# Second maps of two edge networks as 64-row products on alternating row groups

## The chip, the cores and the metric

The kernel runs on one core of a Trainium2 chip. A core has TensorE (matrix products; "PE" in the profile, its weight loads "PEld"), VectorE (DVE), ScalarE (ACT), GpSimd (POOL) and SyncE (SP), with SBUF as working memory and PSUM as the memory that products are written to. The engines run their own instruction streams and wait for each other on semaphores. The metric is the device time of one execution in microseconds, the median over runs.

## The reference

Four graph-network layers follow each other, with a layer norm after each: 50,000 nodes of 160 features (64 scalars and 32 vectors of three components) and 50,000 edges, sorted by destination. The change touches the edge networks of layers 0 and 2. Both turn each edge's scalars into 64 hidden values and these into one weight for each channel of a message:

```python
# layer 0: edge_scalars 64 wide, w 224 wide
hid = jax.nn.silu(edge_scalars @ fc_w1 * _inv(R))
w = hid @ fc_w2 * _inv(FC_HID)
w1, w2, w3, w4, w5 = jnp.split(w, [64, 128, 160, 192], axis=-1)
m_s1 = w1 * es * e0
m_s2 = w4 * jnp.einsum('eci,ei->ec', ev, e1) * _inv(3)
m_v1 = (w2 * es)[:, :, None] * e1[:, None, :]
...
agg_s = jax.ops.segment_sum(mid_s, edge_dst, num_segments=n) * inv_nn
# layer 2: edge_scalars 16 wide, w 192 wide
h = jax.nn.silu(edge_scalars @ (Wfc1 / jnp.sqrt(jnp.float32(FC_IN))))
w = h @ (Wfc2 / jnp.sqrt(jnp.float32(FC_H)))
```

The messages are multiplied by a linear map and summed by destination node. The kernel maps each edge's message first and sums the mapped messages.

## The kernel before

The work of each layer is one pass over the edges and one over the nodes, all engines meeting at a barrier between passes. A pass takes 98 steps of 512 rows, and a step has four tiles of 128 edges. `edges_conv` is the edge pass of layer 0 (called with `cross=True`, messages of three blocks of 128 columns, weights 224 wide) and of layer 2 (`cross=False`, two blocks, weights 192 wide).

For each engine, `rolled` writes out a list of stages, each with a lag in steps, in the order given. That order is fixed by hand, and no planner changes it. On TensorE a step s is:

- `hidden` (L641) of step s: one product of a 128-row stationary weight, which holds fc1 twice, in opposite corners, with 256 columns of features. Edges of tiles 0 and 1 give rows 0 to 63 of `hid_ps`, those of tiles 2 and 3 give rows 64 to 127. ScalarE puts it through silu into `hid` (L701).
- `weights` (L650) of step s-1: four products, one for each tile. Its stationary operand is a 128x128 slice of `hid`, the moving one fc2. Since only half of the slice's rows belong to the tile, fc2 stands twice in the weight tile `w`, once in rows 0 to 63 and once, in other columns, in rows 64 to 127, and the other half of either copy is zero. They write `w_ps`, which has 1 KB per tile and so two tiles in each 2 KB bank.
- `map_and_sum` of step s-2, for tiles k = 0 to 3: `turn` (L658) transposes a tile's message, ScalarE copies it to `turned` (L713, `take`), `linear` (L665) maps it into `m_ps`, and `sums` (L673) adds up the mapped messages of the step before that. The order of one step is turn 0, a wait for VectorE's `combined`, turn 1, sums 0, linear 0, turn 2, sums 1, linear 1, and so on.

VectorE makes the messages of step s-1 out of `w_ps` and the gathered node rows (L528, nine operations in layer 2 and thirteen in layer 0, the first writing `l_tp_ws`), and then, of step s-2, the selection matrix (L400) and `combine` (L756, L759: `l_e_s`, `l_mapped`), which reads what the four `linear` left, after ScalarE's `take_scalars` (L728). GpSimd gathers node rows by four indirect DMAs a step (L380) into two buffers, after the messages that read the same buffer are done.

A float32 product is two records in the trace, each with a weight load, so the four products of `weights` are x8.

Of the kernel before, what the change touches and what calls it, by code (L numbers as in the profile page):

```python
# [25 lines left out]
P = 128  # L26
SUB = 4
STEP = P * SUB
NS, NV = 64, 32
# [19 lines left out]
def reach(eng, sem, count):  # L49

    if isinstance(count, int) and count <= 0:
        return
    eng.wait_ge(sem, count)


def reach_gate(eng, sem, count, gate):

    if isinstance(count, int) and count <= 0:
        return
    eng.wait_ge(sem, count)  # L60
    eng.sem_inc(gate, 1)


def dma_count(t, p, each, period=2):

    if isinstance(t, int):
        return each * (t // period + 1) if t >= 0 else 0
    return (t - p) * (each // period) + each


def rolled(eng, steps, stages, period=2):

    deep = max(sum(stage[1:]) for stage in stages)
    head = max(deep + 1, period)
    while (steps - head) % period:
        head += 1

    def one(s, k, base):  # L80
        for f, lag, *also in stages:
            t = s + k - lag
            if isinstance(t, int) and not 0 <= t < steps + sum(also):
                continue
            f(t, (base + k - lag) % period)

    for s in range(head):
        one(0, s, 0)
    with eng.Fori(head, steps - period + 1, period) as i:
        for k in range(period):  # L90
            one(i, k, head)
    for s in range(deep):
        one(steps, s, steps)


def present(t, steps):

    return not isinstance(t, int) or 0 <= t < steps
# [18 lines left out]
def weight_tile(pr, ctx, sig, name, cols, parts):  # L117

    tile = ctx.enter_context(pr.nc.sbuf_tensor(name, [P, cols], F32))

    def zero(pool):
        pool.memset(tile[:, :], 0.0).then_inc(sig["weights_zeroed"], 1)

    def load(sp):
        sp.wait_ge(sig["weights_zeroed"], 1)
        for r, c, ap, _ in parts:
            sp.dma_start(tile[r:r + ap.shape[0], c:c + ap.shape[1]], ap).then_inc(sig["weights_loaded"], 16)

    def scale(dve):
        dve.wait_ge(sig["weights_loaded"], 16 * len(parts))  # L130
        for r, c, ap, factor in parts:
            part = tile[r:r + ap.shape[0], c:c + ap.shape[1]]
            dve.tensor_scalar(part, part, float(factor), None, ALU.mult).then_inc(sig["weights_ready"], 1)

    return tile, zero, load, scale, len(parts)
# [429 lines left out]
def edges_conv(pr, name, into, fc1, fc2, hidden_in, edge_features, cross, s_parts, v_map, v_factors, n_s, s_columns, v_col):  # L565
# [6 lines left out]
    n_w = fc2.shape[1]  # L572
    with ExitStack() as ctx:
# [8 lines left out]
        hid = [sb(f"hid{p}", [P, half]) for p in range(2)]  # L582
# [2 lines left out]
        mapped = [sb(f"mapped{p}", [P, SUB, width]) for p in range(2)]  # L585
        hid_ps, w_ps, m_ps = ps("hid_ps", [P, 512]), ps("w_ps", [P, SUB, 256]), ps("m_ps", [P, SUB, 256])
        turn_ps = [ps(f"turn_ps{k}", [P, 4 * P]) for k in range(2)]
        c_fc1, c_fc2, c_m = 0, P, P + 2 * n_w

        x_col, e_col = n_s, n_s + 96  # L590
        f_s, f_v, f_x = v_factors
# [3 lines left out]
        else:  # L595
# [3 lines left out]
            cuts = (0, n_s + NV, n_s + P)  # L599
        w, w_zero, w_load, w_scale, w_n = weight_tile(pr, ctx, sig, f"{name}_w", c_m + n_s + P, [  # L600
            (0, c_fc1, fc1, hidden_in ** -0.5), (second, c_fc1 + NS, fc1, hidden_in ** -0.5),
            (0, c_fc2, fc2, NS ** -0.5), (NS, c_fc2 + n_w, fc2, NS ** -0.5)]
            + [(r, c_m + c, ap, f) for r, c, ap, f in s_parts] + v_parts)
        block = ctx.enter_context(nc.Block())

        @block.sync
        def _(sp):
            w_load(sp)
            sp.wait_ge(sig["constants_set"], 8)

            def load(t, p):

                reach(sp, sig["hidden"], t - 1)
                sp.dma_start(feat[p][0:second + hidden_in, :], edge_features[:, bass.ds(t * half, half)]).then_inc(
                    sig[f"feat_loaded{p}"], 16)

            rolled(sp, T, [(lambda t, p: ec.load_index(sp, t, p), 0), (lambda t, p: load(t, p % 2), 1),
                           (lambda t, p: ec.load_dst(sp, t, p % 2), 2), (lambda t, p: ec.store(sp, t, p % 2), 5)], 4)
            ec.load_firsts(sp)
# [13 lines left out]
        @block.tensor  # L633
        def _(pe):
            pe.wait_ge(sig["weights_ready"], w_n)

            def hidden(t, p):
                reach(pe, sig[f"feat_loaded{p}"], dma_count(t, p, 16))

                reach_gate(pe, sig["silu_done"], t, sig["pe_gate"])  # L640
                pe.matmul(hid_ps[:, 0:half], w[:, c_fc1:c_fc1 + P], feat[p][:, :], start=True, stop=True).then_inc(  # L641
                    sig["hidden"], 1)

            def weights(t, p):
                reach(pe, sig["silu_done"], t + 1)

                reach(pe, sig["messages"], t)
                for j in range(SUB):
                    c, of_half = j % 2 * P, c_fc2 + j // 2 * n_w
                    mm = pe.matmul(w_ps[:, j, 0:n_w], hid[p][:, c:c + P], w[:, of_half:of_half + n_w], start=True, stop=True)  # L650
                mm.then_inc(sig["weights"], 1)

            def turn(t, p, k):
                j = SUB - 1 - k

                reach(pe, sig["turn_taken"], SUB * t + k - 1)
                for q in range(tp.blocks):
                    mm = pe.transpose(turn_ps[k % 2][:, q * P:(q + 1) * P], tp.msg[p][:, j, q * P:(q + 1) * P], pr.ident[:, :])  # L658
                mm.then_inc(sig["turned"], 1)

            def linear(t, p, k):
                j = SUB - 1 - k
                reach(pe, sig["turn_taken"], SUB * t + k + 1)
                for q in range(tp.blocks):
                    mm = pe.matmul(m_ps[:, j, cuts[q]:cuts[q + 1]], turned[k % 2][:, q * P:(q + 1) * P],  # L665
                                   w[:, c_m + cuts[q]:c_m + cuts[q + 1]], start=True, stop=True)
                mm.then_inc(sig["linear"], 1)

            def sums(t, p, k):
                j = SUB - 1 - k  # L670

                reach(pe, sig["out_ready"], SUB * t + k)
                pe.matmul(ec.o_ps[k % 2][:, 0:width], ec.sel[p][:, j, :], mapped[p][:, j, :], start=True, stop=True).then_inc(  # L673
                    sig["summed"], 1)

            def map_and_sum(t, p):

                maps, summing = present(t, T), present(t - 1, T)
                if maps:
                    reach(pe, sig["messages"], t + 1)  # L680
                    turn(t, p, 0)

                reach(pe, sig["combined"], t)
                reach(pe, sig["sel_made"], t)
                for k in range(SUB):
                    if maps and k + 1 < SUB:
                        turn(t, p, k + 1)
                    if summing:
                        sums(t - 1, 1 - p, k)
                    if maps:  # L690
                        linear(t, p, k)

            rolled(pe, T, [(hidden, 0), (weights, 1), (map_and_sum, 2, 1)])
            ec.join(pe, m_ps)

# [1421 lines left out]
def build(nc, d, out, T):  # L2117
    with ExitStack() as ctx:
# [11 lines left out]
                   for k, width in enumerate((192, D, D + 2, D + HEADS))]  # L2130
# [11 lines left out]
        k_s, k_v = 0.25 * 96 ** -0.5, 0.25 * 128 ** -0.5  # L2142
        l2s, l2v = d["L0_gnn_lin2_ws"], d["L0_gnn_lin2_wv"]
        edges_conv(pr, "l0", pr.sums[0], d["L0_gnn_fc_w1"], d["L0_gnn_fc_w2"], NS, d["edge_attr_64_halves"], True,
                   [(0, 0, l2s[0:NS, :], k_s), (NS, 0, l2s[NS:96, :], k_s * r3)],
                   l2v, (k_v, k_v, k_v * r2), 96, [(0, 96, 0)], 96)
# [4 lines left out]
        wa, ws, wv = d["L2_gnn_Wa"], d["L2_gnn_Wl2_s"], d["L2_gnn_Wl2_v"]  # L2151

        edges_conv(pr, "l2", pr.sums[2], d["L2_gnn_Wfc1"], d["L2_gnn_Wfc2"], 16, d["edge_attr_16_halves"], False,
                   [(0, 0, wa[0:NS, :], k_m), (NS, 0, wa[NS:96, :], k_m * r3), (0, 1, ws[0:NS, :], k_m),
                    (NS, 1, ws[NS:96, :], k_m * r3)],
# [89 lines left out]
```

## Time and profile before

| | us |
|---|---|
| runs of the kernel before, median of 3 | 6887.14 (6856.0 to 6908.47) |
| the profiled execution, its own time | 6886.36 |
| its span, first to last instruction | 6884.6 |
| mean granted TensorE clock over the span | 0.828 of full |
| edge pass of layer 0 | about 600 to 1340 |
| edge pass of layer 2 | about 3278 to 3905 |

A timeline row gives the start in us from the span's start, the stretch from the first start to the last end of the instructions merged in it, the engine, the line, what is written and read, the shape, and in brackets how long the engine had been idle and who ended that. The ends of matrix products are modelled; their starts are recorded. A granted clock of 1.00 is TensorE's upper level of 2.4 GHz, and 0.5 its lower level of 1.2 GHz.

### The profile page before, as it was taken

Reading aid. Unit: us, or ns where it says so; the run is one execution under the profiler, and the core shown is the slowest. Engines: PE = TensorE matmul, PEld = TensorE weight load, DVE = VectorE, ACT = ScalarE, POOL = GpSimd, SP = SyncE. Lnnn points to the kernel's source line nnn. Section 1 sums busy time; section 2 is a strip of 40 time slices with the busy share of each in tenths; the row PEclk is TensorE's granted clock in tenths of the full one; section 3 lists DMA queues with packets and bytes.
Section 4 is the critical chain, followed back from the end, with each engine's and each line's share of the span. In section 5 each row is a group of like instructions: output and inputs, shape, how many; then the busy total and the mean of one; then the engine's idle time right before and its main releaser. Section 6 shows DMA issues by size and latency. Waiting matters only on the chain. (4 is left out here: it accounts for less than half of the span.)

```text
span 6884.6 us, 142378 instructions
## 1 busy us (share of the span) xinstructions
PE 5237.4 (76%) x33666; PEld 4871.9 (71%) x33666; DVE 5031.1 (73%) x17401; ACT 3595.1 (52%) x9222; POOL 4023.8 (58%) x4009
## 2 busy tenths in 40 slices
PE   3445999844458887999999666648888888886777
PEld 3445999834447776999888655548888888885776
DVE  2114888679977664776677599968888888886787
ACT  0002555468864445998455389953444444443555
POOL 5765555477756665776666466645454445442776
PEclk6557999955579998999999889877788888887777
DMA  7774555478865554887555489952232232232666
GB/s 141 124 128 112 150 150 150 124 209 233 234 167 150 150 149 129 230 229 204 146 160 153 115 245 266 264 167 77 77 79 78 78 78 78 77 78 61 184 194 179
DMA packets 835187, 1031.91 MB, mean 150 GB/s; under 512 B 239251, under 2 KB 544036, under 8 KB 834990
## 3 DMA queue, kind: packets, MB, share of 16 engines
q1 hardware_dynamic: 637454, 700.88, 36.0%
q0 software_dynamic: 183552, 298.16, 18.5%
q10 hardware_dynamic: 14112, 32.12, 1.6%
q8 instruction: 23, 0.38, 0.0%
q14 instruction: 46, 0.38, 0.0%
HBM read 632.17 MB, written 398.48 MB: 150 GB/s over the span
## 5 line engine op out<-in xcount | busy, mean ns | idle before, releaser
L475 POOL DMA_INDIRECT n_s_rows<-sums,n_s_idx x1568 | 1594.2, 1017 | 667.1 <-issue 450.9
L380 POOL DMA_INDIRECT l_e_g<-table_a,l_e_gidx x1176 | 1170.9, 996 | 1269.4 <-DVE l_rows L1985 600.1
L1893 ACT ACTIVATE l_turned<-l_turn_ps 128x384 f32<-128x384 f32 x784 | 365.7, 490 | 819.1 <-PE l_turn_ps L1793 817.7
L410 ACT ACTIVATE l_e_out<-l_e_sums 128x192 f32<-128x192 f32 (+3 forms) x1568 | 479.3, 312 | 411.7 <-PE l_e_sums L848 147.9
L1793 PE MATMUL l_turn_ps<-ident,l_msg 128*128 128x128 f32 x2352 | 435.7, 316 | 209.3 <-DVE l_msg L2009 203.3
L665 PEld LDWEIGHTS l_m_ps<-l_w,l_turned 128*128 128x128 f32 x3920 | 521.8, 191 | 51.9 <-ACT l_turned L713 48.9
L713 ACT ACTIVATE l_turned<-l_turn_ps 128x384 f32<-128x384 f32 (+1 forms) x784 | 322.9, 436 | 447.8 <-PE l_turn_ps L658 446.8
L665 PE MATMUL l_m_ps<-l_w,l_turned 128*128 128x96 f32 (+2 forms) x3920 | 553.7, 272 | 3.1 <-ACT l_turned L713 0.9
L380 POOL DMA_INDIRECT l_e_g<-table_x,l_e_gidx x392 | 394.6, 1007 | 230.9 <-DMA l_e_gidx<-in_edge_index 124.4
L380 POOL DMA_INDIRECT l_e_g<-table_c,l_e_gidx x392 | 433.4, 1106 | 131.2 <-issue 130.9
L1793 PEld LDWEIGHTS l_turn_ps<-ident,l_msg 128*128 128x128 f32 x2352 | 338.6, 178 | 219.3 <-issue 203.2
L1087 PE MATMUL n_acc_a<-n_w,n_xa 128*128 128x160 f32 x784 | 226.8, 465 | 330.3 <-DMA n_xb<-in_xT_narrow 325.4
L211 POOL DMA_INDIRECT first<-first_rows,first_idx x392 | 381.7, 974 | 150.4 <-issue 138.8
L1087 PEld LDWEIGHTS n_acc_a<-n_w,n_xa 128*128 128x128 f32 x784 | 191.9, 310 | 355.5 <-issue 355.5
L267 PE MATMUL p_acc_a<-p_w,p_xa 128*128 128x128 f32 x784 | 196.9, 431 | 310.1 <-DMA p_xb<-in_xT_narrow 303.6
L267 PEld LDWEIGHTS p_acc_a<-p_w,p_xa 128*128 128x128 f32 x784 | 172.1, 324 | 333.0 <-issue 332.7
L673 PE MATMUL l_e_sums<-l_mapped,l_e_sel 128*128 128x192 f32 (+1 forms) x1568 | 390.0, 330 | 5.9 <-DVE l_mapped L759 3.5
L317 DVE TENSOR_TENSOR p_h<-p_acc_a,attr 128x512 f32<-128x512 f32 x98 | 67.8, 691 | 419.8 <-PE p_acc_b L268 245.0
L1819 PE MATMUL l_wh_ps<-l_w,l_turned 128*128 128x64 f32 x1568 | 342.4, 360 | 0.0
L987 ACT ACTIVATE n_x<-n_z,n_norm_bias,n_norm_scale 128x160 f32<-128x160 f32 x784 | 341.4, 509 | 0.3 <-DVE n_norm_bias L980 0.3
L1025 PE MATMUL n_f<-n_w,n_turn_wide 128*128 128x192 f32 x784 | 237.3, 390 | 130.1 <-ACT n_turn_last L1018 130.1
L701 ACT ACT_TABLE_LOAD x2 | 2.6, 1283 | 622.1 <-PE l_hid_ps L641 622.1
(280 smaller groups left out, 17066.8 us busy)
## 6 DMA issues: line engine op xcount, KB each, us to landing
l_e_drow<-in_dst_rows SPq DMA_DIRECT2D x392, 257.0 KB, 3.8
table_x<-n_x SPq DMA_DIRECT2D x196, 320.0 KB
n_x<-table_x SPq DMA_DIRECT2D x196, 320.0 KB
table_a<-n_f SPq DMA_DIRECT2D x196, 320.0 KB
sums<-l_e_out SPq DMA_DIRECT2D x98, 384.0 KB
sums<-l_e_out SPq DMA_DIRECT2D x98, 328.0 KB
sums<-l_e_out SPq DMA_DIRECT2D x98, 324.0 KB
table_a<-p_h ACTq DMA_DIRECT2D x98, 320.0 KB
```

Source lines behind the costliest of these rows:

```text
L211: pool.indirect_dma_start(out=pr.first, out_offset=bass.IndirectOffsetOnAxis(ap=first_idx[p][:, k:k + 1], axis=0), in_=first_rows[p][:, k: ...
L267: pe.matmul(acc_a[p][:, j, :], xa[p][:, j * P:(j + 1) * P], w[:, 0:P], start=True, stop=True)
L380: pool.indirect_dma_start(out=self.rows_in[k][p][:, j, 0:D], out_offset=None, in_=table, in_offset=bass.IndirectOffsetOnAxis(ap=self.gathe ...
L410: act.activation(self.out[p][:, j, 0:self.width], self.o_ps[k % 2][:, 0:self.width], ACT.Copy).then_inc(self.sig["out_ready"], 1)
L475: pool.indirect_dma_start(out=self.rows[p][:, j, :], out_offset=None, in_=self.sums, in_offset=bass.IndirectOffsetOnAxis(ap=self.idx[p][:, ...
L665: mm = pe.matmul(m_ps[:, j, cuts[q]:cuts[q + 1]], turned[k % 2][:, q * P:(q + 1) * P], w[:, c_m + cuts[q]:c_m + cuts[q + 1]], start=True, ...
L673: pe.matmul(ec.o_ps[k % 2][:, 0:width], ec.sel[p][:, j, :], mapped[p][:, j, :], start=True, stop=True).then_inc(sig["summed"], 1)
L987: ins = act.activation(out[:, j, :], z[:, j, :], ACT.Identity, bias=self.bias[q][:, j:j + 1], scale=self.scale[q][:, j:j + 1])
L1087: pe.matmul(acc_a[p][:, j, 0:D], xa[p][:, j * P:(j + 1) * P], w[:, 0:D], start=True, stop=True)
L1793: mm = pe.transpose(turn_ps[k % 2][:, q * P:(q + 1) * P], msg[:, j, q * P:(q + 1) * P], pr.ident[:, :])
L1819: mm = pe.matmul(wh_ps[:, j, NS * (1 + q):NS * (2 + q)], m[:, (1 + q) * P:(2 + q) * P], w[:, c_hv + NS * q:c_hv + NS * (1 + q)], start=Tru ...
L1893: act.activation(turned[k % 2][:, :], turn_ps[k % 2][:, 0:3 * P], ACT.Copy).then_inc(sig["turn_taken"], 1)
```

## The change

fc2 now stands once in each half of the rows, in the same columns of `w` (rows 0 to 63 and rows 64 to 127), so `w` loses 224 or 192 columns. Each product of `weights` reads the 64 rows of `hid` and of `w` that belong to its tile: tiles 0 and 1 use row group 0 to 63, tiles 2 and 3 row group 64 to 127. The order of the four is 0, 2, 1, 3, so that neighbours differ in row group and in the PSUM bank written. All other products stay on 128 rows. Nothing else moves on any engine; the zeroing of `w` (L122) shrinks with it.

```diff
-        c_fc1, c_fc2, c_m = 0, P, P + 2 * n_w
+        c_fc1, c_fc2, c_m = 0, P, P + n_w
...
             (0, c_fc1, fc1, hidden_in ** -0.5), (second, c_fc1 + NS, fc1, hidden_in ** -0.5),
-            (0, c_fc2, fc2, NS ** -0.5), (NS, c_fc2 + n_w, fc2, NS ** -0.5)]
+            (0, c_fc2, fc2, NS ** -0.5), (NS, c_fc2, fc2, NS ** -0.5)]
...
                 reach(pe, sig["messages"], t)
-                for j in range(SUB):
-                    c, of_half = j % 2 * P, c_fc2 + j // 2 * n_w
-                    mm = pe.matmul(w_ps[:, j, 0:n_w], hid[p][:, c:c + P], w[:, of_half:of_half + n_w], start=True, stop=True)
+                for j in (0, 2, 1, 3):
+                    c, of_half = j % 2 * P, slice(j // 2 * NS, j // 2 * NS + NS)
+                    mm = pe.matmul(w_ps[:, j, 0:n_w], hid[p][of_half, c:c + P], w[of_half, c_fc2:c_fc2 + n_w], start=True, stop=True)
                 mm.then_inc(sig["weights"], 1)
```

## Rows read from the trace of the kernel before

**Rows 1.** The page: busy us and share of span, instructions.

```profile
PE 5237.4 (76%) x33666; PEld 4871.9 (71%) x33666; DVE 5031.1 (73%) x17401; ACT 3595.1 (52%) x9222; POOL 4023.8 (58%) x4009
```

**Rows 2.** Busy time by stretch (start:end, length, engines, PEclk, DMA share, GB/s): two edge passes.

```profile
600.00:1340.00 740.00, 732.25 (x5243) 691.45 (x5243) 625.42 (x1565) 388.37 (x1067) 400.31 (x391) 0.99 0.50 147
3278.00:3905.00 627.00, 603.28 (x4116) 541.68 (x4116) 454.85 (x1179) 316.87 (x1078) 386.03 (x392) 0.99 0.54 152
```

**Rows 3.** Timeline of PE, part of a layer 0 step.

```profile
1106.96 0.65 PE L641 MATMUL l_hid_ps<-l_feat,l_w 128*128 128x256 f32 x2
1107.45 1.68 PE L650 MATMUL l_w_ps<-l_w,l_hid 128*128 128x224 f32 x8
1108.96 0.82 PE L658 MATMUL l_turn_ps<-ident,l_tp_msg 128*128 128x128 f32 x6
1109.62 0.49 PE L673 MATMUL l_e_sums<-l_mapped,l_e_sel 128*128 128x192 f32 x2
```

**Rows 4.** Timeline of PEld, the weight loads of the same stretch.

```profile
1108.77 0.77 PEld L658 LDWEIGHTS l_turn_ps<-ident,l_tp_msg 128*128 128x128 f32 x6
...
1110.11 0.19 PEld L665 LDWEIGHTS l_m_ps<-l_w,l_turned 128*128 128x128 f32 x1 [0.30 <-ACT l_turned L713]
```

**Rows 5.** Timeline of DVE, same stretch.

```profile
1108.35 0.56 DVE L759 TENSOR_TENSOR l_mapped<-l_m_ps,l_e_s 128x384 f32<-128x384 f32 x1
1109.26 0.42 DVE L528 TENSOR_TENSOR l_tp_ws<-l_w_ps,l_e_g 128x256 f32<-128x256 f32 x1 [0.35 <-PE l_w_ps L650]
```

**Rows 6.** Timeline of ACT, same stretch.

```profile
1109.57 0.87 ACT L713 ACTIVATE l_turned<-l_turn_ps 128x384 f32<-128x384 f32 x2 [1.15 <-PE l_turn_ps L658]
```

**Rows 7.** Timeline of PE, part of a layer 2 step.

```profile
3504.81 1.46 PE L650 MATMUL l_w_ps<-l_w,l_hid 128*128 128x192 f32 x8
3506.11 0.77 PE L658 MATMUL l_turn_ps<-ident,l_tp_msg 128*128 128x128 f32 x4
3506.72 0.44 PE L673 MATMUL l_e_sums<-l_mapped,l_e_sel 128*128 128x162 f32 x2
```

**Rows 8.** Timeline of PEld, same stretch of layer 2.

```profile
3506.44 0.20 PEld L658 LDWEIGHTS l_turn_ps<-ident,l_tp_msg 128*128 128x128 f32 x2 [0.19 <-DVE l_mapped L759]
...
3507.04 0.30 PEld L665 LDWEIGHTS l_m_ps<-l_w,l_turned 128*128 128x128 f32 x2
```

**Rows 9.** Line L665 of both passes: idle of PEld before it (us, times).

```profile
  ACT l_turned L713: 49.8, 173
```

**Rows 10.** Line L650 alone by stretch: PE busy (x), PEld busy (x), clock, DMA.

```profile
3300.00:3620.00 320.00, 77.38 (x423) 71.53 (x424) 1.00 0.57 160
3630.00:3880.00 250.00, 58.90 (x312) 51.21 (x312) 1.00 0.55 152
```

**Rows 11.** Waits of DVE, 3630 to 3880: us in total, times, longest.

```profile
DVE l_tp_ws L528 <- DMA l_e_g<-table_a,l_e_gidx: 27.7, 13, 3.6
```

**Rows 12.** Timeline of PEld in layer 3, around a product of 16 active columns.

```profile
5913.03 0.63 PEld L1819 LDWEIGHTS l_wh_ps<-l_w,l_turned 128*128 128x128 f32 x4
5913.52 0.15 PEld L1854 LDWEIGHTS l_small_ps<-ident,l_logits 128*16 128x16 f32 x1
5913.63 0.36 PEld L1793 LDWEIGHTS l_turn_ps<-ident,l_msg 128*128 128x128 f32 x3
```

**Rows 13.** Timeline of PE in layer 3, ahead of a product of 16 active rows.

```profile
5905.17 1.73 PE L1784 MATMUL l_wh_ps<-l_w,l_feat 128*128 128x224 f32 x8
```

**Rows 14.** Timeline of PEld, the load of that product.

```profile
5906.84 0.14 PEld L1861 LDWEIGHTS l_small_ps<-ident,l_top 16*128 16x128 f32 x1 [0.28 <-issue]
```

**Rows 15.** Timeline of ACT, what that load waits for.

```profile
5906.30 0.40 ACT L1925 ACTIVATE l_values<-l_small_ps 128x256 f32<-128x256 f32 x1
```

**Rows 16.** Timeline of PEld: four loads in a row of 64 rows in one row group.

```profile
3945.42 0.93 PEld L1346 LDWEIGHTS n_f<-n_w,n_b_col 64*128 64x128 f32 x4 [27.65 <-issue]
```

**Rows 17.** Timeline of PEld: four loads of 128 rows, at the same pace.

```profile
6307.33 0.97 PEld L1819 LDWEIGHTS l_wh_ps<-l_w,l_turned 128*128 128x128 f32 x4
```

**Rows 18.** Timeline of POOL at the start of layer 0's edge pass.

```profile
587.70 0.77 POOL L122 MEMSET l_w<- 128x800 f32 x1 [11.06 <-POOLq L114]
```

## Prediction

> **What bounds the kernel now.** I began with the page: over the whole span no engine is full [rows 1], so the average says nothing on two passes out of eight. The windows of the two edge passes do: PE is busy 732 of 740 us in layer 0 and 603 of 627 us in layer 2, at a granted clock of 0.99, with DVE at 85% and 73% [rows 2]. A busy PE is not yet a bound, since ends are modelled, so the timelines come next.
>
> In layer 0 each step runs on PE without a gap from `hidden` to the first `sums` [rows 3]. The eight records of `weights` (L650) start at 1107.45, the transposes at 1108.96: 1.51 us, 0.189 for each record. In layer 2 it is 1.30 us, 0.1625 each [rows 7]. What comes after tells what an earlier end is worth. The loads of turn 0 and turn 1 start at 1108.77 [rows 4], ScalarE copies the turned tiles from 1109.57 [rows 6], and the first load of `linear` starts at 1110.11, after 0.30 us of idle that ends with that copy [rows 4]. Without it, it could have started with the second record of `sums`, 0.16 after 1109.62 [rows 3], at 1109.78. So the path is weights, turn 0, ScalarE's copy, linear 0, and an earlier end of `weights` moves all four.
>
> A second path limits how far: linear 3, ScalarE's `take_scalars`, VectorE's `combine`, turn 1. It does not pass through `weights`. In layer 0 `l_mapped` ends at 1108.91 [rows 5] and turn 1's first load starts with turn 0's third product, 0.22 behind 1108.96 [rows 3], at 1109.18. A load follows such an end by 0.05 us in layer 2, where the row has it wait for DVE [rows 8], so turn 1 has 0.22 us of room in layer 0. In layer 2 it has none: the row says that it waited for `l_mapped`. What remains there is the idle ahead of linear 0: `sums` starts at 3506.72 [rows 7], its second record ends some 0.14 later (162 of 192 columns of 0.1625), and linear's load comes at 3507.04 [rows 8], 0.18 us on.
>
> **The room.** Layer 0 can give back at most 0.33 + 0.22 = 0.55 us per step, layer 2 about 0.18. All the idle that ScalarE's copies cause ahead of L665 is 49.8 us [rows 9]; with 98 x 0.22 = 22 us of turn 1's room the change can gain 71 us at the very most. And not every step of layer 2 counts. Of its 98 steps, 53 (x423 over 8) lie in the 320 us from 3300 and 39 (x312 over 8) in the 250 us from 3630 [rows 10]: 6.05 against 6.41 us per step. In the later stretch VectorE waits 13 times for gathered rows, 27.7 us in all [rows 11]; there GpSimd's gathers set the pace and a faster `weights` gains nothing. I count 57 steps of layer 2.
>
> **The change, part by part.** Instruction counts, semaphores and columns streamed stay as they are. Three things change.
>
> 1. *Neighbours in different row groups.* The two records of one product stay in one group and keep their pace of 0.189 (0.1625). At the three changes of group the next product can start while the last one streams. No row before shows two row groups side by side. Bounds: no overlap, 0; or every start as early as its load allows. Loads of 128 columns follow each other every 0.11 us (six transposes in 0.66 us, 1108.96 to 1109.62 [rows 3]), and in the trace a load starts when the product ahead of it starts, so it runs one ahead. With one ahead, a change of group costs 0.11 instead of 0.189: 3 x 0.079 = 0.24 us a step in layer 0, and 3 x 0.052 = 0.16 in layer 2. Were loads pulled further ahead, the starts would be at 0, 0.19, 0.22, 0.41, 0.44, 0.63, 0.66, 0.85, and turn 0 at 1.04 instead of 1.51: 0.47, and in layer 2 0.32. I take the first, the order of loads that the trace shows, and keep 0 and 0.47 (0.32) as ends.
>
>    The Trainium skill ("TensorE: Matmul & The Clock Gate", The mechanism) says that matmuls of different row groups start about 4 ns apart and that the engine pulls loads of another group ahead. No run here shows that yet; by it the sum would be nearer the second case.
>
> 2. *Going into 64-row products and back*, twice a step. Before, the load of the next product starts with the last product's start in both places. Lower bound 0: a product of 16 active columns stands between full ones in layer 3, and its load and the next load follow at 0.11 us each [rows 12]. Upper bound, if the array must finish first: PE's L650 block ends 0.17 us after 1108.96 (1107.45 + 1.68), where its last product started 0.19 before that. So turn 0's load would come 0.36 late, turn 0 at 0.36 + 0.11 - 0.19 = 0.28 late; about the same going in. A switch of rows has one witness: the 16-row load of L1861 starts at 5906.84, 0.06 before the modelled end of the product ahead (5905.17 + 1.73) [rows 13, 14]. So the full finish isn't waited for, but it isn't shown free either: it also waits for ScalarE's L1925, which ends at 5906.70 [rows 15] and explains it alone. I take 0 and keep 0.56 us a step as the other end.
>
>    The Trainium skill speaks against this: "TensorEngine Tiling (Array Packing)", Key Properties, says that a change of tiling mode, not of tile, drains TensorE. The switch of columns in [rows 12] shows none; for rows this is the second rival below.
>
> 3. *Loads of 64 rows.* Four of them in one row group take 0.93 us and four of 128 rows 0.97 at the same slow pace [rows 16, 17]: nothing gained or lost. The zeroing of `w` takes 0.77 us for 800 columns [rows 18] and gets 28% narrower: 0.2 us per pass, 0.4 in all, at the head of the pass with nothing to cover it.
>
> VectorE gets its weights earlier, but starts L528 no sooner than `l_mapped` allows; it was 85% busy and has room. GpSimd's next gather follows the messages; in the steady steps it isn't late.
>
> **Sum.** Layer 0: 98 x 0.24 = 23.5 us (under the 0.55 of room). Layer 2: 57 x 0.16 = 9 us (under the 0.18). With the zeroing 33 us. The profiled execution took 6886.36 us, 0.8 under the median of 6887.14, so the sum holds for the median: **6854 us**.
>
> **Rivals.**
>
> - *Loads pulled further ahead*, no price for switching: layer 0 98 x 0.47 = 46, layer 2 57 x 0.18 = 10, so 6831 us. Chance 0.15. For: nothing in the rows forbids it once the groups differ. Against: the trace never shows a load two ahead.
> - *The array finishes before each change between 128 and 64 rows, and overlap works*: 0.56 - 0.24 = 0.32 late in layer 0, 0.40 in layer 2: 98 x 0.32 + 57 x 0.40 = 54 us, 6941 us; with loads pulled ahead 0.09 and 0.24, 22 us, 6909 us. Slower than before. It decides as soon as a switch costs over 0.12 us. For: the late load in [rows 14]. Against: its other explanation, and [rows 12]. Chance 0.25.
> - *Finish at each change and no overlap at all*: 0.56 x (98 + 57) = 87 us, 6974 us. Chance 0.10.
> - *It doesn't do what it says*: products of different row groups run one after the other, and switching is free. Then nothing moves, 6887 us. For: the two records of each product write one bank after the other and share PSUM's path out of the array. Chance 0.15.
> - On all of these lies the state of layer 2's pass. If the late gathers [rows 11] cover the whole pass it costs 57 x 0.36 = 21 us, if they vanish it gives back 39 x 0.36 = 14 us. Which of them a new step length brings can't be read, and the three runs before already lie 52 us apart.
>
> The forecast keeps 0.35.
>
> **How the numbers follow.** A measurement of this kernel tells a change of about 1%, 69 us, from none. Range: from the second case with 16 us of spread below it (6815) up to the drained case with overlap (6935); what is left out is the drained case without overlap and part of the one with. Faster by over 1% needs pulled-ahead loads and the gathers' help: 0.05. Slower by over 1%: the drained case without overlap, and a little of the other: 0.11. Within 1%: 0.84.
>
> **What would show it.** Right: in layer 0 the x8 row of L650 shrinks so that turn 0 follows after 1.27 us instead of 1.51, the idle ahead of L665 falls from 0.30 to about 0.06, and a step takes 0.24 us less; in layer 2 the step falls less where turn 1 waits for `l_mapped`. Drained: an idle of PEld ahead of L650's first load and ahead of L658's. No overlap: eight starts at 0.189 as before. Pulled ahead: starts of different groups almost together. The forecast is wrong if the clock falls from 1.00 in these passes, since half of the rows now rest in a fifth of the step; I see no row for it, and give it no chance of its own.

## The result and the profile after

The changed kernel takes 6855.2 us in the median of 20 runs (6829.65 to 6872.35), the kernel before 6886.95 us in 20 runs beside it (6856.0 to 6908.47): a ratio of 0.9948, 95% interval 0.9938 to 0.9959. That is 32 us between the two medians and 36 us (28 to 43) by the ratio. The profiled execution took 6854.22 us. The forecast's total holds, but by luck: the trace shows that it is a sum of two wrong terms and one that never came.

The page's busy line and the two edge passes by stretch, of the changed kernel (columns as in [rows 1, 2]):

```profile
PE 5176.7 (76%) x33666; PEld 4717.2 (69%) x33666; DVE 5024.0 (73%) x17401; ACT 3619.9 (53%) x9222; POOL 4012.2 (59%) x4009
```

```profile
614.00:1332.00 718.00, 702.11 (x5292) 609.74 (x5292) 624.25 (x1570) 401.22 (x1079) 393.80 (x391) 0.98 0.53 152
3258.00:3874.00 616.00, 571.87 (x4116) 466.43 (x4116) 455.11 (x1182) 335.30 (x1078) 384.83 (x392) 0.98 0.56 155
```

Only TensorE's rows moved; the other engines do the same work. From the first product of `edges_conv` to its last, layer 0's pass fell from 752 to 716 us and layer 2's from 626 to 614 us. These 48 us are more than the difference of the two profiled executions, 32 us, because the changed kernel's first edge pass begins 14 us later (its first product at 614.4 instead of 600.2 us): the pass ahead of it, which the change does not touch, ended later. Its last instruction was one of VectorE at 590.9 us in this execution, and one of GpSimd at 576.6 us in the one before. The granted clock is 0.98 over both edge passes, against 0.99 before, so TensorE stays at its upper level.

Timeline of TensorE in a layer 0 step of the changed kernel, products and then weight loads, to set against [rows 3, 4]:

```profile
1105.17 0.65 PE L641 MATMUL l_hid_ps<-l_feat,l_w 128*128 128x256 f32 x2
1105.75 1.03 PE L650 MATMUL l_w_ps<-l_w,l_hid 64*128 64x224 f32 x8
1106.71 1.15 PE L658 MATMUL l_turn_ps<-ident,l_tp_msg 128*128 128x128 f32 x6
1107.70 0.49 PE L673 MATMUL l_e_sums<-l_mapped,l_e_sel 128*128 128x192 f32 x2
```

```profile
1105.12 0.30 PEld L641 LDWEIGHTS l_hid_ps<-l_feat,l_w 128*128 128x128 f32 x2
1105.75 0.68 PEld L650 LDWEIGHTS l_w_ps<-l_w,l_hid 64*128 64x128 f32 x8 [0.33 <-issue]
1106.71 0.31 PEld L658 LDWEIGHTS l_turn_ps<-ident,l_tp_msg 128*128 128x128 f32 x3 [0.28 <-issue]
1107.31 0.31 PEld L658 LDWEIGHTS l_turn_ps<-ident,l_tp_msg 128*128 128x128 f32 x3 [0.29 <-DVE l_mapped L759]
...
1107.91 0.41 PEld L665 LDWEIGHTS l_m_ps<-l_w,l_turned 128*128 128x128 f32 x3
```

Three things stand here that [rows 3, 4] do not have. From the first start of `weights` to turn 0 it is 0.96 us instead of 1.51. Ahead of L650's first load and ahead of turn 0's load the loader now rests, 0.33 and 0.28 us, with "issue" as the reason: the profile names no engine that it waits for. And the idle ahead of `linear` 0 (L665) is gone; what is late now is turn 1, which waits for VectorE. VectorE's row for that:

```profile
1106.70 0.56 DVE L759 TENSOR_TENSOR l_mapped<-l_m_ps,l_e_s 128x384 f32<-128x384 f32 x1
```

It ends at 1107.26, and turn 1's load follows 0.05 us later. The group of L665's loads on the changed kernel's page, whose last figures are the idle ahead of it:

```profile
L665 PEld LDWEIGHTS l_m_ps<-l_w,l_turned 128*128 128x128 f32 x3920 | 526.3, 192 | 18.0 <-ACT l_turned L713 16.5
```

ScalarE's copies hold it up for 16.5 us in both passes together, against 48.9 in the same line of the page of the kernel before ([rows 9] have 49.8, counted load by load; counted so, it is 18.3 here).

How the eight starts stand is hidden in a merged row, so I cut windows of some nanoseconds (a window shows what is running in it). TensorE's products in three of them, 1105.74 to 1105.757, 1105.758 to 1105.77, and 1106.051 to 1106.06:

```profile
1105.75 0.45 PE L650 MATMUL l_w_ps<-l_w,l_hid 64*128 64x224 f32 x1
...
1105.75 0.46 PE L650 MATMUL l_w_ps<-l_w,l_hid 64*128 64x224 f32 x2
...
1105.75 0.65 PE L650 MATMUL l_w_ps<-l_w,l_hid 64*128 64x224 f32 x4
```

The recorded starts are 1105.753 and .760, 1106.046 and .053, 1106.236 and .242, 1106.425 and .431: always two together, 6 to 7 ns apart. From the first pair to the second it is 0.29 us, and 0.19 from then on. So each row group runs its own stream, after its first product at the pace that one stream had before; the longer first distance belongs to the price of the row change, below.

Over the pass, the distance from step to step of layer 0 (first start of L650 to the next, median) falls from 7.487 to 7.082 us. In layer 2 the steady steps fall from 6.008 to 5.84 and 5.97 in turn, 0.10 on average, and the mean over the pass from 6.24 to 6.13.

### The profile page after: what moved, and what is told of

Its sections match the earlier page's. It is cut to its first block and busy times, and to the rows that moved or that the text cites. A ratio compares the mean times of both kernels' runs of the same rounds, so it can differ in the third digit from the quotient of the medians.

```text
span 6852.4 us, 142378 instructions
## 1 busy us (share of the span) xinstructions
PE 5176.7 (76%) x33666; PEld 4717.2 (69%) x33666; DVE 5024.0 (73%) x17401; ACT 3619.9 (53%) x9222; POOL 4012.2 (59%) x4009
## 5 line engine op out<-in xcount | busy, mean ns | idle before, releaser
L665 PE MATMUL l_m_ps<-l_w,l_turned 128*128 128x96 f32 (+2 forms) x3920 | 543.6, 270 | 2.7 <-ACT l_turned L713 1.8
L665 PEld LDWEIGHTS l_m_ps<-l_w,l_turned 128*128 128x128 f32 x3920 | 526.3, 192 | 18.0 <-ACT l_turned L713 16.5
L658 PE MATMUL l_turn_ps<-ident,l_tp_msg 128*128 128x128 f32 x1960 | 359.3, 285 | 23.3 <-DVE l_mapped L759 17.6
```

## The experiments

Each ran with the kernel before on the same chip, and each ratio is to that. The kernels' steps are compared by the same median distance, each from one profiled execution.

### Overlap and the price of the row change, apart

"Row change" is short for going from products on 128 rows to products on 64, or back. Four kernels. The first is the change with the row groups in plain order:

```diff
-                for j in (0, 2, 1, 3):
+                for j in range(SUB):
```

> The change with the four products in the order 0, 1, 2, 3, so that the row group changes once in a step and not three times. Theory A (what the changed kernel's trace shows: the two row groups are two streams that run side by side, each with a start every 0.19 us, and loads are pulled ahead across several products): order doesn't matter as long as both groups are in the queue, the eight starts still take about 0.76 us, the time is that of the change, 32 us under the kernel before. Theory B (only neighbouring products can run side by side): tiles 0 and 1 fill four starts alone, then 2 and 3 four more, with one overlap of 0.19 us; with 0.35 us for the two switches between 128 and 64 rows a layer 0 step is 0.16 us longer than before, in all 15 to 25 us slower than before.

Measured: 6831.39 us, ratio 0.9947 (0.9927 to 0.9967); layer 0 step 7.088 us. TensorE's products of this kernel in two narrow windows, 1104.1 to 1104.39 and 1104.384 to 1104.5:

```profile
1104.38 0.45 PE L650 MATMUL l_w_ps<-l_w,l_hid 64*128 64x224 f32 x1
...
1104.38 0.47 PE L650 MATMUL l_w_ps<-l_w,l_hid 64*128 64x224 f32 x2
```

The starts still stand in pairs, now 13 to 14 ns apart (1104.381 and .395, 1104.675 and .688, and so on). In this order two whole products of one group, four records, precede the first of the other. The trace does not name the tile of a record, but two records of one group never start this close (at least 0.189 us apart in the next kernel), so a pair must be one record of each group. The second group's work is then taken up ahead of records that stand before it, and the alternation in the change does nothing for the time.

The second is the change with all four products in one row group, so that tiles 2 and 3 get the weights of other edges:

```diff
-                    c, of_half = j % 2 * P, slice(j // 2 * NS, j // 2 * NS + NS)
+                    c, of_half = j % 2 * P, slice(0, NS)
```

> The change with all four products on rows 0 to 63 (tiles 2 and 3 read the rows of tiles 0 and 1, so their weights are those of other edges): 64-row products without a second row group. Theory A (each step pays about 0.20 us for going from 128 to 64 rows and 0.15 us for going back, and gains 0.76 us only because two groups run side by side): eight starts at 0.189 us as before, the load of the first and that of the next transpose 0.3 us late; a layer 0 step 7.49 + 0.35 = 7.84 us, a layer 2 step 6.01 + 0.3, in all 50 to 65 us slower than before (0.7 to 0.95%). Theory B (the late loads in the changed kernel are semaphore waits of a step that has become shorter, switching is free, as forecast): 7.49 and 6.01 us, no change against before.

Measured: 6927.76 us, ratio 1.0087 (1.0063 to 1.0112); layer 0 step 7.827 us. Its timeline, products and then loads:

```profile
1100.60 1.78 PE L650 MATMUL l_w_ps<-l_w,l_hid 64*128 64x224 f32 x8
1102.31 0.87 PE L658 MATMUL l_turn_ps<-ident,l_tp_msg 128*128 128x128 f32 x6
```

```profile
1100.60 1.43 PEld L650 LDWEIGHTS l_w_ps<-l_w,l_hid 64*128 64x128 f32 x8 [0.33 <-issue]
1102.31 0.64 PEld L658 LDWEIGHTS l_turn_ps<-ident,l_tp_msg 128*128 128x128 f32 x6 [0.28 <-issue]
```

The overlap is gone (1.71 us from `weights` to turn 0) and the two rests are as in the change, 0.33 and 0.28 us. This is the price of the change of rows alone: 7.827 - 7.487 = 0.34 us for the way in and the way back. And 7.827 - 7.082 = 0.745 is what the second row group gives.

The third is the kernel before with the rows changed four times a step, from tile to tile, and nothing to overlap:

```diff
-                    mm = pe.matmul(w_ps[:, j, 0:n_w], hid[p][:, c:c + P], w[:, of_half:of_half + n_w], start=True, stop=True)
+                    rows = slice(0, NS) if j % 2 else slice(0, P)
+                    mm = pe.matmul(w_ps[:, j, 0:n_w], hid[p][rows, c:c + P], w[rows, of_half:of_half + n_w], start=True, stop=True)
```

> The kernel before with tiles 1 and 3 computed from rows 0 to 63 alone and tiles 0 and 2 on 128 rows (the weights of tile 3 come out as zero): four changes between 128 and 64 rows in a step, no two row groups side by side. Theory A (a change costs 0.35 us for each pair of in and out): 0.69 us a step in layer 0 (8.18 us) and 0.6 in layer 2, in all 100 to 125 us slower than before (1.5 to 1.8%), with a load late by about 0.3 us at each change. Theory B (a change of rows is free): as before.

Measured: 7007.11 us, ratio 1.0191 (1.0168 to 1.0213); layer 0 step 8.223 us. Its loads:

```profile
1104.18 0.41 PEld L651 LDWEIGHTS l_w_ps<-l_w,l_hid 128*128 128x128 f32 x2
1104.86 0.29 PEld L651 LDWEIGHTS l_w_ps<-l_w,l_hid 64*128 64x128 f32 x2 [0.28 <-issue]
1105.43 0.30 PEld L651 LDWEIGHTS l_w_ps<-l_w,l_hid 128*128 128x128 f32 x2 [0.28 <-issue]
1106.01 0.29 PEld L651 LDWEIGHTS l_w_ps<-l_w,l_hid 64*128 64x128 f32 x2 [0.28 <-issue]
1106.58 0.64 PEld L659 LDWEIGHTS l_turn_ps<-ident,l_tp_msg 128*128 128x128 f32 x6 [0.28 <-issue]
```

Every change of rows has its rest of 0.28 us and costs (8.223 - 7.487) / 4 = 0.184 us on average. The price goes with the number of changes, and both directions pay.

The fourth has the change in layer 0 alone (`cross` picks the layout and the rows; against the kernel before):

```diff
-                for j in range(SUB):
-                    c, of_half = j % 2 * P, c_fc2 + j // 2 * n_w
+                for j in (0, 2, 1, 3) if cross else range(SUB):
+                    c = j % 2 * P
+                    rows = slice(j // 2 * NS, j // 2 * NS + NS) if cross else slice(0, P)
+                    of_half = c_fc2 if cross else c_fc2 + j // 2 * n_w
...
```

> The change in layer 0 alone; layer 2 keeps its 128-row products and the doubled fc2. Theory A (0.405 us less for each of 98 steps in layer 0 where the step was bound by weights, turn 0, ScalarE's copy; 0.10 us in the undisturbed steps of layer 2): 38 to 40 us less than before from layer 0, so the time is as low as the whole change's or a few us off. Theory B (both layers give back in the ratio of the forecast, 23 to 9): about 23 us less than before.

Measured: 6829.04 us, ratio 0.9944 (0.9922 to 0.9966); steps 7.081 us in layer 0 and 6.007 in layer 2. The whole gain is there with layer 0 alone, as far as the two intervals can tell.

### Where layer 2's gain went, and what bounds the step next

The counterpart, with the change in layer 2 alone (the same diff with `not cross`):

> The change in layer 2 alone; layer 0 keeps its 128-row products. Theory A (in layer 2 turn 1 already waited for l_mapped, so of about 0.3 us that weights and its switches give back only 0.10 us reach the step, and only where late gathers don't set the pace): 57 x 0.10 = 6 us, up to 10, under the kernel before. Theory B (what layer 0 gives back is worth as much here, 0.3 us in 57 to 98 steps): 17 to 29 us.

Measured: 6866.5 us, ratio 1.0007 (0.9996 to 1.0017). Nothing: by the interval at most 3 us are gained. In the profiled execution VectorE waited 18 times, 38.3 us in all, for gathered rows in layer 2's pass.

Then the order of the transposes. First, turn 1 ahead of the wait for VectorE's `combined`, on top of the change:

```diff
                     reach(pe, sig["messages"], t + 1)
                     turn(t, p, 0)
+                    turn(t, p, 1)
...
-                    if maps and k + 1 < SUB:
+                    if maps and 0 < k and k + 1 < SUB:
```

> The change with turn 1 moved ahead of the wait for combined (it does not need it; sums 0 and linear 0, which do, stay behind it). In the changed kernel turn 1's first load starts 0.05 us after l_mapped ends in every step of layer 0. Theory A (two paths end together: VectorE's combine and ScalarE's copy of turn 0, after which linear 0's load starts 0.05 us later as well): the wait moves from turn 1 to sums 0 and linear 0, a step gains at most 0.05 us, in all 0 to 8 us under the change. Theory B (the wait of turn 1, 0.3 us of idle of the loads, is the bound by itself): 0.2 to 0.3 us a step, 25 to 45 us under the change.

Measured: 6828.72 us, ratio 0.9949 (0.9933 to 0.9966); layer 0 step 7.080 us, as with the change. Turn 1's wait for VectorE is gone and the step is no shorter: `linear` 0's first load still starts 0.05 us after ScalarE's copy of turn 0 ends, as it does in the change, and that copy ends at about the same time as the combine. Two paths end together. In layer 2, where turn 1 had no room, the median step falls to 5.80 us.

Second, turn 0 moved ahead of `weights`, so that the copy runs beside `weights`:

```diff
+            def turn_first(t, p):
+                reach(pe, sig["messages"], t + 1)
+                turn(t, p, 0)
...
-                    reach(pe, sig["messages"], t + 1)
-                    turn(t, p, 0)
+                    turn(t, p, 1)
...
-                    if maps and k + 1 < SUB:
+                    if maps and 0 < k and k + 1 < SUB:
...
-            rolled(pe, T, [(hidden, 0), (weights, 1), (map_and_sum, 2, 1)])
+            rolled(pe, T, [(hidden, 0), (turn_first, 2), (weights, 1), (map_and_sum, 2, 1)])
```

> The change with turn 0 ahead of weights and turn 1 behind it, ahead of the wait for combined, so that ScalarE's copy of turn 0 runs beside weights. Turn 0 and weights wait for the same messages, so no wait is added. Theory A (linear 0 waits for the chain weights, switch, turn 0, copy): linear 0 comes about 0.28 us earlier in layer 0, step 6.80 us instead of 7.08, and 0.2 to 0.3 us earlier in layer 2 where gathers allow; 27 + 17 us under the change, 70 to 76 us under the kernel before (1.0 to 1.1%). Theory B (VectorE is the next bound: weights end 0.33 us later, so messages start later): half of that or nothing.

Measured: 6790.09 us, ratio 0.9891 (0.9874 to 0.9908), the fastest version of this study. Layer 0 step 6.813 us. Its loads in a layer 0 step:

```profile
1100.40 0.47 PEld L658 LDWEIGHTS l_turn_ps<-ident,l_tp_msg 128*128 128x128 f32 x3
1101.04 0.68 PEld L650 LDWEIGHTS l_w_ps<-l_w,l_hid 64*128 64x128 f32 x8 [0.17 <-issue]
1101.99 0.31 PEld L658 LDWEIGHTS l_turn_ps<-ident,l_tp_msg 128*128 128x128 f32 x3 [0.28 <-ACT l_turned L716]
```

The rest before L650 shrank from 0.33 to 0.17 us, since a product of 128 columns goes ahead of it instead of one of 256. Turn 1's 0.28 us is put down to ACT here, though the load starts 0.28 us after the last 64-row product, as in every kernel above.

Third, the same order with 128-row products, on the kernel before:

> The same reordering on the kernel before, with 128-row products in their old order. Theory A (ScalarE's copy ahead of linear 0 was 0.33 us of idle in layer 0 and 0.18 in layer 2 plus turn 1's wait): step 7.16 us in layer 0 and about 5.8 in layer 2, 32 + 14 = 46 us under the kernel before, so this order alone is worth more than the row groups alone. Theory B (the late start of messages takes it back): under 15 us.

Measured: 6821.14 us, ratio 0.9934 (0.992 to 0.9947); layer 0 step 7.220 us. In layer 0 the two edits add: the step falls by 0.267 us with the order alone, by 0.405 with the row groups alone, by 0.674 with both. Over the whole kernel the order alone is worth 45 us, the row groups 36 and both 75 (ratios times 6887): the order also shortens layer 2's steady step, from 6.007 to 5.80 us, and there the median is 5.80 with the row groups as well (VectorE waited 21 times for gathered rows, 53.0 us, in the version with both, and 4 times, 16.2 us, with the order alone).

### Late gathers

To take them away, the two edge passes got four buffers of gathered rows instead of two, and ScalarE's and VectorE's loops a period of four:

```diff
-        self.rows_in = [[sb(f"e_g{k}_{p}", [P, SUB, row_width]) for p in range(2)] for k in range(len(tables))]
+        self.rows_in = [[sb(f"e_g{k}_{p}", [P, SUB, row_width]) for p in range(bufs)] for k in range(len(tables))]
...
-        reach_gate(pool, sig[self.rows_read], t - 1, sig["pool_gate"])
+        reach_gate(pool, sig[self.rows_read], t + 1 - self.bufs, sig["pool_gate"])
```

This on the kernel before, on the change, and on the version with turn 0 first:

> The kernel before with four buffers of gathered rows instead of two in the two edge passes, so that a gather may start two steps earlier. Theory A (in layer 2 gathers that land late set the pace of a third of the steps): the steps of layer 2 all take 6.0 us, mean 6.02 instead of 6.24, in all 20 to 25 us less; layer 0 unchanged at 7.49. Theory B (the late landings are contention of transfers, which an earlier start does not avoid but moves to other transfers): mean step of layer 2 stays at 6.1 to 6.3, no more than 8 us.

> The change with four buffers of gathered rows. Theory A (late gathers swallow what the change gives to layer 2): mean step of layer 2 5.90 to 5.92 us, 0.10 under that of the kernel before with four buffers; 98 x 0.405 + 98 x 0.10 = 50 us under that one, 70 to 75 under the kernel before. Theory B (turn 1's wait for l_mapped leaves nothing in layer 2 whatever the gathers do): mean step of layer 2 as with four buffers and 128-row products, 40 us under that one.

> The change with turn 0 ahead of weights, turn 1 ahead of the wait for combined, and four buffers of gathered rows. Theory A: layer 0 step 6.81 us as without the buffers, layer 2 mean 5.80 us instead of 6.07; 26 us under the version with two buffers, 95 to 105 us under the kernel before (1.4 to 1.5%). Theory B (VectorE's own 85% becomes the bound, or transfers collide): within 8 us of the version with two buffers.

| four buffers on | us | ratio (95%) | layer 0 step | layer 2 step | layer 3 edge pass |
|---|---|---|---|---|---|
| the kernel before | 6963.29 | 1.0126 (1.0105 to 1.0147) | 7.487 | 6.007 | 1825 |
| the change | 6922.15 | 1.0061 (1.0046 to 1.0076) | 7.080 | 5.835 | 1830 |
| turn 0 first, 64 rows | 6887.75 | 1.0009 (0.9999 to 1.0019) | 6.810 | 5.660 | 1836 |

Waits of VectorE for gathered rows in layer 2's pass, of the change with two buffers and then with four (us in total, times, longest):

```profile
DVE l_tp_ws L528 <- DMA l_e_g<-table_a,l_e_gidx: 28.7, 14, 3.7
```

```profile
DVE l_tp_ws L529 <- DMA l_e_g<-table_a,l_e_gidx: 7.3, 1, 7.3
```

With four buffers the wait for gathered rows is left once, at the head of the pass, and layer 2's pass takes 605 us on the kernel before and 588 on the change: 0.17 us a step. So late gathers do swallow what the change gives to layer 2. By the ratios the change is worth 45 us with four buffers and 36 with two.

But all three are slow, because layer 3's edge pass, which no edit touches, grew to 1825 to 1836 us, from 1717 to 1729 in every version with two buffers. The last run asks whether it comes with layer 0's buffers or layer 2's, with four buffers in layer 2 alone (`bufs=2 if cross else 4`), on the version with turn 0 first:

> The version with turn 0 ahead of weights (e7), with four buffers of gathered rows in layer 2's edge pass alone; layer 0 keeps its two. Theory A (the longer third-layer pass is tipped by where each pass leaves TensorE and the tables, not by the gathers of a pass): layer 2 falls from e7's 609 us to about 576 as in e11, layer 3's edge pass stays at 1717 to 1725 us, and the time is 96 to 104 us under the kernel before: about 6780 beside one of 6880. Theory B (it comes with four buffers wherever they stand, or with the memory they take): layer 3's edge pass takes some 1830 us, and the time is near the kernel before, 0 to 15 us over or under it. Layer 0 in both: 6.81 us per step, pass about 698 us.

Measured: 6884.67 us, ratio 1.0020 (1.0007 to 1.0032), layer 2's pass 577 us, layer 3's 1833. Theory B's numbers. A stretch of layer 3's pass by windows, of the kernel before, of it with four buffers, and of this last run:

```profile
4800.00:5500.00 700.00, 602.75 (x3683) 564.01 (x3683) 594.34 (x1596) 286.14 (x817) 341.74 (x329) 0.81 0.30 78
```

```profile
4800.00:5500.00 700.00, 617.26 (x3456) 579.38 (x3454) 558.22 (x1495) 270.24 (x768) 306.10 (x306) 0.75 0.28 73
```

```profile
4800.00:5500.00 700.00, 617.51 (x3439) 580.05 (x3437) 556.47 (x1491) 269.91 (x764) 306.06 (x306) 0.74 0.28 73
```

The same work at a granted clock of 0.81 in one and 0.75 or 0.74 in the others. The distances from step to step of layer 3 (first start of its first product) repeat. In the kernel before they are 20.04, 17.43, 17.24, 15.62, 14.13, 17.95 us (mean over the pass 17.12); in the last run they are 20.01, 17.42, 17.19, 20.10, 17.24, 20.20, 17.24, 17.37 (mean over the pass 18.24), and the short steps are gone. The change and the version with turn 0 first, both with four buffers, do the same. The kernel before with four buffers does so too but for one stretch in the middle, where a few steps fall to 14 to 16.5 us, and then returns. Why buffers of an earlier pass tip the later one from one repeating pattern into the other is not settled, nor whether the lower clock is the cause of the longer steps or goes with them. That they sit in layer 2 is enough; neither the length of the earlier passes (layer 2's took 594 us in the kernel before with turn 0 first, which has the short pattern, and 605 in the kernel before with four buffers, which has the long one) nor layer 0's buffers decides it, and whether it is the place of something in memory or the period of the loops was not tried.

## Why the prediction came out, point by point

**What bounds it, and the room.** Right for layer 0. The forecast had the path of `weights`, turn 0, ScalarE's copy and `linear` 0, behind it a second one over `l_mapped`, and 0.55 us of room. The step fell by 0.405 us, the copy's idle vanished, and turn 1 came to wait for `l_mapped`. The room was smaller in every other step: turn 1 had 0.08 and 0.22 us in turn (its load started 0.136 or 0.270 us after `l_mapped`, and now 0.053), while the forecast read one step and took 0.22 for all.

**Term 1, neighbours in different row groups: 0.24 us, measured 0.76.** This is the step that failed. It took the one-ahead order of loads for a rule, since the trace showed no other, although every product of that trace stood in one and the same row group. Eight starts take 4 x 0.189 = 0.757 us instead of 8 x 0.189 = 1.51. (Measured by the step against the kernel with one row group it is 0.745.) Even the rival with loads pulled further ahead (0.47) was too small: it let one loader serve both groups at 0.11 us per load. The first loads of the two groups start 7 ns apart (1105.751 and .758), so even that isn't shared.

The sentence of the Trainium skill that the forecast draws on ("TensorE: Matmul & The Clock Gate", The mechanism), starts about 4 ns apart and loads of another group pulled ahead, tells what happened better than the term did. These runs show 6 to 7 ns, and 13 to 14 in plain order.

**Term 2, the change of rows: 0 us, measured 0.345.** The second failed step, and its witness was misread. [Rows 14] have a 16-row load after 128-row products. The forecast set its start against the modelled end of the product ahead, and had its 0.28 us explained by ScalarE, though the row itself says "issue". Two answers of the same trace would have told. The line L1861 by itself, in the kernel before (what its idle ended with: us, times), and the last two products ahead of it:

```profile
  issue: 32.1, 97
  ACT l_values L1925: 1.5, 1
```

```profile
5906.36 0.54 PE L1784 MATMUL l_wh_ps<-l_w,l_feat 128*128 128x224 f32 x2
```

In 97 steps of 98 the load waits for no engine, 0.33 us each. From the start of the last L1784 product (5906.554 in this step) to its own start it is 0.280 or 0.281 us in 50 steps and 0.361 to 0.363 in 45. A load that does wait for ScalarE starts 0.05 us after the end it waits for (L665 after `l_turned`, in nearly every layer 0 step); this one starts 0.13 or 0.21 us after the end of L1925. And the shorter of its two distances is the 0.28 us of every row change after 224 columns in the kernels above. Where the longer comes from was not followed up.

The size has a pattern. From the start of the last product before the change of rows to the first load after it:

| columns of that product | in us | pace of such products | the rest |
|---|---|---|---|
| 128 (turn 0 first) | 0.200 | 0.108 | 0.09 |
| 192 | 0.250 | 0.1625 | 0.09 |
| 224 | 0.278 | 0.189 | 0.09 |
| 256 (`hidden`) | 0.307 | 0.216 | 0.09 |

The pace is the recorded distance from such a product to the next where rows don't change, 0.216 from `hidden` to `weights` in the kernel before. So the load comes 0.09 us later than the next product would have started, whatever the columns. On top comes what usually lies hidden, the load itself: after the rest the second product follows the first by 0.293 instead of 0.189 us, and in turn 0 by 0.165 instead of 0.108. Together 0.09 + 0.10 going in and 0.09 + 0.06 back: 0.34, which the kernel with one row group measures as 0.340. The forecast's upper end, 0.56, came from modelled ends, which run later than that. The Trainium skill ("TensorEngine Tiling (Array Packing)", Key Properties) warns that a change of tiling mode drains TensorE; the row changes agree with it, at this price, while the change of columns in [rows 12] shows nothing of the kind.

**The sum.** By the measured terms a layer 0 step should be 7.487 + 0.345 - 0.757 = 7.075 us; it is 7.082. The forecast's net was 0.24, the true one 0.41: 98 x 0.405 = 40 us instead of 23.5. Layer 0 gave 16 us more than forecast and layer 2 9 us less, and the sum of the parts, 40 us, lies within the interval of the measured ratio (28 to 43). That the forecast's 33 us fit the measured 32 to 36 is luck.

**Layer 2: 9 us, measured about nothing.** The forecast was 57 steps of 0.16 us. With four buffers a step gained 0.17, but that is not the forecast's term. By the measured terms the change offers 4 x 0.1625 - 0.345 = 0.305 us a step (the price is the same here: 6.352 us with one row group, 6.007 before). What bounds the step is the second path: turn 1's load starts 0.05 us after `l_mapped` in nearly every steady step, before and after, and with turn 1 moved ahead of that wait the step falls to 5.80. The forecast had rightly read that turn 1 has no room here, and put the room at 0.18 us; its term of 0.16 lies close to that by chance. With two buffers a steady step gained only 0.10 (why less than with four was not followed up), and the pass lost even that to late gathers, which still cost 28.7 us in 14 waits in the profiled execution. The count of 57 fits the kernel before (58 of 97 distances lie between 5.9 and 6.1 us), but late gathers come and go from one execution to the next; the prediction named this as 21 us one way and 14 the other and left it out of the sum. Layer 2's pass took 614 us in this execution, but 616 in the kernel that didn't change it and 625 in the one that changed nothing else, so pass lengths scatter by more than the term, and the timed pair says nothing is gained (ratio 1.0007).

**Term 3, small loads and the zeroing:** no run tells it apart from nothing in the time. The zeroing itself is shorter, as forecast, 0.58 us instead of the 0.77 of [rows 18]:

```profile
601.79 0.58 POOL L122 MEMSET l_w<- 128x576 f32 x1 [25.91 <-POOLq L114]
```

The weights' transfers start right behind it. From there to the first product it is 12.0 us in this execution, against 11.7 in the one before (602.39 to 614.39, 588.49 to 600.19), so 0.2 us a pass is less than these transfers scatter.

**The rivals.** Of "pulled ahead" the mechanism is right and the size too small; of "the array finishes" the wait at each change is right and the size too large (what the load waits for, the traces don't name). Both signs that the prediction had named for them, an idle ahead of the two loads and starts almost together, stand in the trace. The forecast combined the two only once, inside the second rival, and came to 22 us slower than before, with the overlap 0.29 us too small and the price 0.22 us too large. Its own case held neither, and its number is right only because one error offsets the other. "No overlap at all" with the price is the kernel with one row group (+60 us, where the rival said +87 for somewhat fewer steps). "It doesn't do what it says" is out.

## What to carry to other kernels

A product that uses 64 of 128 rows can share the array with one in the other half at no cost of pace, in both orders tried, so two such streams take the time of one. In every kernel here the two groups wrote different PSUM banks; whether they would overlap on one bank was not tried. Going from full to half rows and back costs 0.34 us at the upper clock, whether a product of 128 or of 256 columns goes ahead, so gather enough half-row products between two changes. Read a candidate witness over all its instances before giving it two explanations: an idle that ends with no other engine in 97 steps of 98, and comes in the size of another row change, is the engine's own. And where a fixed chain of engine to copy to engine stands beside the sped-up work, moving the head of that chain ahead of the work can give as much as the speed-up: here 45 us (36 to 55) for turn 0, against 36 (28 to 43) for the row groups.

## What the hardware showed that I had not expected

- Two row groups are two independent streams, loads included: first loads 7 ns apart, product starts 6 to 7 ns apart, 13 to 14 ns when the groups' products stand four records apart in the program.
- A change of active rows holds the next load back until 0.09 us after the time at which the next product would have started, and costs the load that is no longer hidden besides, in both directions between 128 and 64 rows. The load from 128 to 16 rows shows the same distance (0.281 us after 224 columns) in half of the steps.
- A long pass can settle into one of two repeating patterns of step lengths, with a mean granted clock of 0.81 or 0.75 on TensorE, and be 1720 or 1830 us long for identical work. In the one profile taken of each version the pattern held over the pass, but for a few steps in the middle of one. An edit in an earlier pass chose between them. It outweighs everything else in this study, and a version should be judged with it set aside.
